# Whole-row transfers in place of split ones, and the Wout conversion moved into the scan, in a transformer layer with linear attention and a mixture of experts

## What was changed

Every split transfer becomes one `dma_start` over whole rows (or over all chunks of a half of the weights), with the same bytes, tiles and waits. The Wout conversion becomes a function, `emit_wout_conv`, that is called for two turns at the end of each of the eight head pairs of the scan instead of in one loop ahead of it; its waits are the same.

```diff
-    def dma2(eng, out_ap, in_ap, sem, cols, nsplit):
-        step = cols // nsplit
-        for k in range(nsplit):
-            t.inc(eng.dma_start(out=out_ap[:, k * step:(k + 1) * step],
-                                in_=in_ap[:, k * step:(k + 1) * step]), sem, 16)
-        return t.count[sem]
...
-        dma2(sync, s_wqcf[:, par * 3 * C:(par + 1) * 3 * C],
-             d_wqkv[i * P:(i + 1) * P, :], dQp[par], 3 * C, 6)
+        t.inc(sync.dma_start(out=s_wqcf[:, par * 3 * C:(par + 1) * 3 * C],
+                             in_=d_wqkv[i * P:(i + 1) * P, :]), dQp[par], 16)
...
-        for k in range(3):
-            t.inc(sync.dma_start(out=d_wqkvb[i * P:(i + 1) * P, k * 2 * KB:(k + 1) * 2 * KB],
-                                 in_=s_wqcb[:, par * 3 * C + k * 2 * KB: par * 3 * C + (k + 1) * 2 * KB]),
-                  dQs[par], 16)
+        t.inc(sync.dma_start(out=d_wqkvb[i * P:(i + 1) * P, :],
+                             in_=s_wqcb[:, par * 3 * C:(par + 1) * 3 * C]), dQs[par], 16)
...
-            dma2(scal, s_cvf[:, par * C:(par + 1) * C], d_wffn[i * P:(i + 1) * P, :],
-                 dEp[par], C, 2)
+            t.inc(scal.dma_start(out=s_cvf[:, par * C:(par + 1) * C],
+                                 in_=d_wffn[i * P:(i + 1) * P, :]), dEp[par], 16)
...
-            for k in range(2):
-                t.inc(scal.dma_start(out=d_wall[i * P:(i + 1) * P, k * KB:(k + 1) * KB],
-                                     in_=s_cvb[:, par * C + k * KB: par * C + (k + 1) * KB]),
-                      dDp[par], 16)
+            t.inc(scal.dma_start(out=d_wall[i * P:(i + 1) * P, :],
+                                 in_=s_cvb[:, par * C:(par + 1) * C]), dDp[par], 16)
...
-                for kk in range(4):
-                    src = d_wqkvb[hf * KB + kk * 2 * P: hf * KB + (kk + 1) * 2 * P,
-                                  colbase:colbase + KB].rearrange("(c p) n -> p c n", p=P)
-                    dst = s_wcg[:, (hf * 8 + 2 * kk) * KB:(hf * 8 + 2 * kk + 2) * KB].rearrange(
-                        "p (c n) -> p c n", n=KB)
-                    t.inc(sync.dma_start(out=dst, in_=src), dWp[hf], 16)
+                src = d_wqkvb[hf * KB:(hf + 1) * KB, colbase:colbase + KB].rearrange(
+                    "(c p) n -> p c n", p=P)
+                dst = s_wcg[:, hf * 8 * KB:(hf + 1) * 8 * KB].rearrange("p (c n) -> p c n", n=KB)
+                t.inc(sync.dma_start(out=dst, in_=src), dWp[hf], 16)
...
-    for i in range(NCH):
-        par = i % 2
-        if i >= 2:
-            t.wait(sync, dv, wo_cvt[i - 2])
-        else:
-            t.wait(sync, pe, qkv_mm_done[(5, 1)])
-        dma2(sync, s_cvf2[:, par * C:(par + 1) * C], d_wout[i * P:(i + 1) * P, :],
-             dQp[par], C, 2)
...
+    woc = {"i": 0}
+
+    def emit_wout_conv(n):
+        for _ in range(n):
+            i = woc["i"]
+            if i >= NCH:
+                return
+            woc["i"] = i + 1
+            par = i % 2
+            if i >= 2:
+                t.wait(sync, dv, wo_cvt[i - 2])
+            else:
+                t.wait(sync, pe, qkv_mm_done[(5, 1)])
+            t.inc(sync.dma_start(out=s_cvf2[:, par * C:(par + 1) * C],
+                                 in_=d_wout[i * P:(i + 1) * P, :]), dQp[par], 16)
+            t.wait(vec, dQp[par], t.count[dQp[par]])
+            if i >= 2:
+                t.wait(vec, dVw[par], wo_st[i - 2])
+            t.inc(vec.tensor_copy(s_cvb2[:, par * C:(par + 1) * C],
+                                  s_cvf2[:, par * C:(par + 1) * C]), dv)
+            wo_cvt[i] = t.count[dv]
+            t.wait(sync, dv, wo_cvt[i])
+            t.inc(sync.dma_start(out=d_woutb[i * P:(i + 1) * P, :],
+                                 in_=s_cvb2[:, par * C:(par + 1) * C]), dVw[par], 16)
+            wo_st[i] = t.count[dVw[par]]
...
         emit_ffn_conv(2)
+        emit_wout_conv(2)
     e_scan_pe = t.count[pe]
+    emit_wout_conv(NCH)
+    e_woutcv_dv = t.count[dv]
```

More of the change, by code:

```diff
@@ L379, in build_program @@
                 t.wait(sync, dv, ln_state["stats_dv"].get(pt - 2, 0))
-            dma2(sync, s_xstr[:, par * C:(par + 1) * C], d_xp[pt * P:(pt + 1) * P, :],
-                 dXp[par], C, 4)
+            t.inc(sync.dma_start(out=s_xstr[:, par * C:(par + 1) * C],
+                                 in_=d_xp[pt * P:(pt + 1) * P, :]), dXp[par], 16)
             x_ev[pt] = t.count[dXp[par]]
@@ L489, in build_program @@
             t.wait(sync, dv, own_stats[tt - 2])
-        dma2(sync, s_xstr[:, par * C:(par + 1) * C], d_x[tt * P:(tt + 1) * P, :],
-             dXp[par], C, 4)
+        t.inc(sync.dma_start(out=s_xstr[:, par * C:(par + 1) * C],
+                             in_=d_x[tt * P:(tt + 1) * P, :]), dXp[par], 16)
         xev = t.count[dXp[par]]
@@ L513, in build_program @@
             t.wait(sync, pe, wcg_user[0])
[L514 to L519, removed]
+            src = d_wqkvb[hf * KB:(hf + 1) * KB, cg * KB:(cg + 1) * KB].rearrange(
+                "(c p) n -> p c n", p=P)
+            dst = s_wcg[:, hf * 8 * KB:(hf + 1) * 8 * KB].rearrange("p (c n) -> p c n", n=KB)
+            t.inc(sync.dma_start(out=dst, in_=src), dWp[hf], 16)
             wcg_ld[hf] = t.count[dWp[hf]]
@@ L738, in build_program @@
                 t.wait(sync, pe, wostr_used[tpi * NCH + i - 2])
-            dma2(sync, s_wostr[:, wpar * C:(wpar + 1) * C], d_woutb[i * P:(i + 1) * P, :],
-                 dGp[wpar], C, 2)
+            t.inc(sync.dma_start(out=s_wostr[:, wpar * C:(wpar + 1) * C],
+                                 in_=d_woutb[i * P:(i + 1) * P, :]), dGp[wpar], 16)
             lev = t.count[dGp[wpar]]
@@ L782, in build_program @@
             t.wait(sync, dv, resid_ev[tt])
[L783 to L786, removed]
+            t.inc(sync.dma_start(out=d_x1[tt * P:(tt + 1) * P, :],
+                                 in_=s_x1t[:, par * C:(par + 1) * C]), dOp[par], 16)
             x1_dma[tt] = t.count[dOp[par]]
@@ L851, in build_program @@
             t.wait(sync, dDp[1], e_ffncv_st[1])
-        dma2(sync, s_out[:, tt * C:(tt + 1) * C], d_x1[tt * P:(tt + 1) * P, :], dS, C, 2)
+        t.inc(sync.dma_start(out=s_out[:, tt * C:(tt + 1) * C], in_=d_x1[tt * P:(tt + 1) * P, :]), dS, 16)
         seed_ev[tt] = t.count[dS]
@@ L874, in emit_wi_load @@
         r0 = e * 3 * M + hc * P
-        dma2(scal, s_wi[:, par * C:(par + 1) * C], d_wall[r0:r0 + P, :], dFp[par], C, 2)
+        t.inc(scal.dma_start(out=s_wi[:, par * C:(par + 1) * C], in_=d_wall[r0:r0 + P, :]), dFp[par], 16)
         r1 = e * 3 * M + M + hc * P
-        dma2(scal, s_wi[:, (2 + par) * C:(3 + par) * C], d_wall[r1:r1 + P, :], dFp[par], C, 2)
+        t.inc(scal.dma_start(out=s_wi[:, (2 + par) * C:(3 + par) * C], in_=d_wall[r1:r1 + P, :]), dFp[par], 16)
         wi_dma[(e, hc)] = (par, t.count[dFp[par]])
@@ L889, in emit_wo_load @@
         r0 = e * 3 * M + 2 * M
[L890 to L895, removed]
+        src = d_wall[r0:r0 + M, cs * KB:(cs + 1) * KB].rearrange("(h p) n -> p h n", p=P)
+        dst = s_wo[:, par * NHC * KB:(par + 1) * NHC * KB].rearrange("p (h n) -> p h n", n=KB)
+        t.inc(sync.dma_start(out=dst, in_=src), dGp[par], 16)
         wo_dma[(e, cs)] = (par, t.count[dGp[par]])
@@ L992, in build_program @@
         t.wait(sync, dv, y_evac[(NE - 1, tt, 1)])
[L993 to L996, removed]
+        t.inc(sync.dma_start(out=d_y[tt * P:(tt + 1) * P, :], in_=s_out[:, tt * C:(tt + 1) * C]),
+              dOp[tt % 2], 16)
     if DEBUG_TAPS:
```

## The program it belongs to

```python
B, N, C = x.shape                      # 2, 4096, 2048
qkv = (x @ Wqkv + bqkv)                # C x 3C
attn = lightning_attn(q, k, v, slopes) # S = decay*S + k^T v, block by block
return out @ Wout + bout               # C x C
...
logits = jnp.dot(xf, w_gate)           # 8 experts, top 2
h0 = ragged_dot(sorted_x, wi_0); h1 = ragged_dot(sorted_x, wi_1)
out_sorted = ragged_dot(silu(h0) * h1, wo)   # M = 1024
...
x = x + attn(layernorm(x)); x = x + ffn(layernorm(x))
```

## Where the time went without the edit

| what | value |
| --- | --- |
| time, median of 2 runs | 6890.92 us (6882.27 to 6899.57) |
| the profiled execution's own time | 6679.68 us |
| its span on the slowest core | 6640.6 us |
| TensorE (PE) busy | 3076.0 us, 46% |
| VectorE (DVE), ScalarE (ACT) busy | 889.3 us, 889.7 us |
| chain that ended last | PE 41%, DMA 25%, ACT 10%, DVE 9%, issue 7% |
| of it, the load of the FFN weights (s_cvf<-wffn_im) | 17% |
| DMA queues: ScalarE's (q10), SyncE's (q1) | 147456 packets, 369.16 MB; 161984 packets, 361.06 MB |
| bytes moved | HBM read 579.10 MB, written 151.01 MB |

### One profiled run, no edit

One profiled execution on the slowest core, in us unless ns is written; L12 is line 12 of the kernel. 1 busy time (PEld: TensorE's weight loads), 2 busy tenths in 40 slices (PEclk: granted clock), 3 DMA queues, 4 the chain that ended last, 5 costly groups with the idle time before them and its releaser, 6 DMA issues.

```text
span 6640.6 us, 40980 instructions; the slowest of 8 cores (6607.8 to 6640.6 us)
## 1 busy us (share of the span) xinstructions
PE 3076.0 (46%) x13620; PEld 1336.0 (20%) x13620; DVE 889.3 (13%) x1577; ACT 889.7 (13%) x2498; POOL 0.2 (0%) x4
## 2 busy tenths in 40 slices
PE   0002044054053053063336771444447888888887
PEld 0001021021021021021112330111113333333333
DVE  1111101101101101101010001222110111111111
ACT  1001003003013012022041000442120000000000
POOL 0000000000000000000000000000000000000000
PEclk9999576576575575575657885556768999999999
DMA  6764632633624524524321115001334111112112
GB/s 180 229 208 151 200 120 93 204 115 106 201 104 136 186 89 146 190 76 158 123 72 54 51 51 164 1 1 57 132 103 140 64 59 63 57 64 70 64 57 76
DMA packets 309643, 732.86 MB, mean 110 GB/s; under 512 B 30616, under 2 KB 30873, under 8 KB 309436
## 3 DMA queue, kind: packets, MB, share of 16 engines
q10 hardware_dynamic: 147456, 369.16, 17.2%
q1 hardware_dynamic: 161984, 361.06, 16.1%
HBM read 579.10 MB, written 151.01 MB: 110 GB/s over the span
## 4 chain that ended last, share of the span: by engine, by line
PE 41%; DMA 25%; ACT 10%; DVE 9%; issue 7%; ACTq 4%; SPq 3%; DVEq 0%
DMA s_cvf<-wffn_im 17%; PE pb L423 4%; PE pb L425 4%; PE pb L970 4%; DVE s_cvb L308 3%; PE pb L972 3%; PE pb L926 3%; PE pb L927 3%; PE pb L929 3%; PE pb L928 3%; PE pb L537 3%; PE pb L539 3%; DMA s_wcg<-wqkvb 3%; DMA s_wqcf<-wqkv 2%; ACTq L313 2%
## 5 line engine op out<-in xcount | busy, mean ns | idle before, releaser
L423 PE MATMUL pb<-s_wcg,s_lnT 128*128 128x512 bf16 x1536 | 612.6, 399 | 1393.2 <-ACT s_kvst L442 1213.3
L425 PE MATMUL pb<-s_wcg,s_lnT 128*128 128x512 bf16 x1536 | 610.1, 397 | 0.0
L352 PE MATMUL pb<-s_ident,s_lntile 128*128 128x128 bf16 x512 | 135.7, 265 | 1015.1 <-ACT s_lntile L342 772.9
L970 PE MATMUL pb<-s_wo,s_inter 128*128 128x512 bf16 x1024 | 397.8, 388 | 244.8 <-DVE s_out L985 208.6
L423 PEld LDWEIGHTS pb<-s_wcg,s_lnT 128*128 128x128 bf16 x1536 | 156.6, 102 | 1600.6 <-issue 1437.3
L308 DVE CAST s_cvb<-s_cvf 128x2048 bf16<-128x2048 f32 x192 | 235.7, 1227 | 1499.9 <-DMA s_cvf<-wffn_im 1499.9
L926 PE MATMUL pb<-s_lnT,s_wi 128*128 128x512 bf16 x1024 | 389.0, 380 | 30.5 <-DMA s_wi<-wall 18.4
L972 PE MATMUL pb<-s_wo,s_inter 128*128 128x512 bf16 x1024 | 397.7, 388 | 0.0
L927 PE MATMUL pb<-s_lnT,s_wi 128*128 128x512 bf16 x1024 | 389.1, 380 | 0.0
L928 PE MATMUL pb<-s_lnT,s_wi 128*128 128x512 bf16 x1024 | 388.9, 380 | 0.0
L929 PE MATMUL pb<-s_lnT,s_wi 128*128 128x512 bf16 x1024 | 388.9, 380 | 0.0
(11 more groups left out here) (124 smaller groups left out, 2853.7 us busy)
## 6 DMA issues: line engine op xcount, KB each, us to landing
s_cvf<-wffn_im ACTq DMA_DIRECT2D x384, 512.0 KB, 5.1
s_wcg<-wqkvb SPq DMA_DIRECT2D x240, 512.0 KB, 8.3
wall<-s_cvb ACTq DMA_DIRECT2D x384, 256.0 KB, 2.5
s_wi<-wall ACTq DMA_DIRECT2D x256, 256.0 KB, 3.4
s_wqcf<-wqkv SPq DMA_DIRECT2D x96, 512.0 KB, 9.3
s_wostr<-woutb SPq DMA_DIRECT2D x128, 256.0 KB, 3.0
s_wo<-wall SPq DMA_DIRECT2D x64, 512.0 KB, 5.9
wqkvb<-s_wqcb SPq DMA_DIRECT2D x48, 512.0 KB, 5.0
```

What stands on the lines that cost most here:

```text
L352: t.inc(ten.transpose(pbankb(bk, P), s_lntile[:, par * C + ch * P: par * C + (ch + 1) * P], s_ident[:]), pe)
L423: ten.matmul(pbank(2 * pt4, 512), lhs, s_wcg[:, i * KB:i * KB + 512], start=st_, stop=False)
L425: ten.matmul(pbank(2 * pt4 + 1, 512), lhs, s_wcg[:, i * KB + 512:(i + 1) * KB], start=st_, stop=False)
L970: ten.matmul(pbank(ybanks[0], 512), lhs, wosl[:, hc * KB: hc * KB + 512], start=st_, stop=sp)
```

## On the chip

Change in run time: -3.7%.

The changed kernel takes 6474.51 us (median of 11 runs, 6406.03 to 6831.28) where the kernel before takes 6892.15 us (median of 10, 6671.07 to 6994.98). Both medians hold executions in which some cores were granted a lower TensorE clock; the comparison leaves those out and gives a ratio of 0.9632, with a 95% interval of 0.9562 to 0.9702. On the 6890.92 us of before that is 6637 us, 254 us less.

A forecast was written before the change was run, and what follows sets the result against it. The prediction took the chain of waits to bound the kernel, with FFN turns bound by latency and transfer. Its terms, 77 + 67 + about 5, near 150 us, took 6890 to 6740 us, range 6610 to 6880 us.

The forecast's parts named there:

- the FFN turn is bound by the wait for its load: FFN weight conversion: turns bound by latency and transfer, VectorE waiting for data; the load holds 17% of the chain, about 1,120 us.
- each issue removed ahead of the load shortens it: FFN weight conversion: one store issue for two takes 0.40 us off each of 192 turns, 77 us.
- The step that failed: FFN weight conversion: the second load issue lies under the transfer of the first half, so nothing was credited for it.
- The Wout term: Wout conversion, moved to head-pair ends: the 127 us TensorE stop becomes about 60 us exposed, so 67 us are gained.
- The Wqkv term: Wqkv conversion: the queue looks already full in a 20.7 us turn, so larger transfers bring up to 0.5 us a turn.
- The other merged transfers: Other merged loads, outside the FFN, Wout and Wqkv conversions: fetched ahead; the sum adds about 5 us beyond 77 and 67.
- The way to slower: FFN loads: one 1 MB transfer lands 1.5 us later in 192 turns, costing 288 us, about 7030 us; slower chance 0.10.

## Looking back

### Why the prediction was right, and which of its terms were too small

The kernel became faster, as forecast, by 254 us (ratio 0.9632) where about 150 us were forecast. The main cause is the conversion of the FFN weights, 192 turns of load, cast and store in a row: from first to last cast it takes 2861 us before and 2720 us after, 141 of the 242 us by which the traces differ. With its transfers alone made whole (one load and one store a turn in place of two and two), and all else as before, it takes 2735 us. The second cause is the Wout conversion, with 69 us; moved alone, with its transfers still split, it gave 58.

- **That the FFN turn is bound by the wait for its load, and that each issue removed ahead of the load shortens it, was right.** A turn is one after the other: cast 1.23 us, store issue, load issue, landing. VectorE still waits 1391.6 us for that load. With the store made one transfer and the load still in two, the 191 steps lost 58 us; the forecast had 77, from 0.40 us a turn. The turn of 7.7 us that the forecast read was one of the shorter ones; the median was 8.51 us.
- **The step that failed: the second load issue was said to lie under the transfer of the first half and to be worth nothing.** With the load made one transfer and the store still in two, the stretch lost 48 us, a quarter of a microsecond in each step. Two halves issued 0.45 us apart ended later than one whole issued with the first: 6.13 us after the first issue, against 5.81. The Trainium skill, "DMA: Bandwidth & Descriptors", section "Rules for kernel authors", says of transfers to two halves of the partitions that they serialize on the same 16 engines and that one transfer should be used. The halves here are of columns, and the trace agrees as far as the pair gained nothing from being two (6.13 us against 5.81). The median turn went from 8.51 to 7.65 us, 0.86 us less, where 0.40 us less was forecast. Sized by the runs, the term is 126 to 141 us in place of 77.
- **The Wout term was right, 67 us forecast and 69 measured, but that the two are so close is luck, as two errors cancelled.** The stop of 134 us between the last QKV matmul and the scan's first value matmul shrank to 7 us. The scan itself grew by 43 us (437.2 to 480.2), 5.4 us for each head pair where 6 to 8 were expected, about 60 us in all. Behind the scan the wait for the first Wout weights grew from 4.6 to 19.4 us, which was not foreseen: the last turn has no scan left to hide under, the load of Wout waits for its store, and the loads of x, fetched early before, are now issued behind it and ahead of the Wout weights on the same queue, which then take 8.5 us to arrive (4364.3 to 4372.8).
- **The Wqkv term was too small, and its reason only half right.** Up to 0.5 us a turn was forecast, from a queue already full; the turn fell from 20.2 to 19.2 us, some 16 us in all. A full queue fits what the six load pieces did: as one load, with the store still in three, the turn took 21.4 us, so merging them brought nothing. But the store ahead of them was on the path: whole, with the load still in six, 19.0 us; and issued behind the load, in its old pieces, 16.2 us.
- **The other merged transfers were forecast at about nothing**; the output projection and the experts are 7 and 9 us shorter. No run isolates them. The 9 us of the experts are there on every core (1611.8 to 1615.9 us from the first to the last of their matmuls, 1621.3 to 1624.0 before); the 7 us are less than the cores differ among themselves.
- **The way to slower, a 1 MB transfer that lands later than the pair, did not happen.** Counted from the first load issue, the whole load landed earlier than the second of the halves did, by 0.3 us.

What stays open: why before the change FFN turns alternated (8.80 us for odd and 8.01 us for even turns, medians, mean of eight cores) and no longer do (7.68 and 7.60). They did not alternate either with all transfers in their old pieces and only the load issued ahead of the store (7.80 and 7.75 us). So four transfers a turn do not by themselves bring it about. With the load alone whole, the longer turns were the even ones on cores 1, 3, 5 and 7 and the odd ones on the other four. It was not tried whether this belongs to the buffer, the address or the queue.

### What to carry to other kernels

In a loop of load, cast and store on one queue, everything issued between the cast and the next load is on the path: count issues there by the turn, the load's own extra pieces included, and put the store behind the next load. Here the order alone, without any merge, brought 205 us, and merging together with the move 284 us, each in one pair of runs against the same single run of before; by the mean spans of the traces it was 155 and 242 us. The two together were not run. Nor was it tried to issue the load a turn earlier still: the load of one turn waits for the cast of the turn before in every kernel here, though there are two load buffers. Work moved into the gaps of another stage should be followed to that stage's end: what had been fetched early may now queue behind it.

### What the runs showed of the hardware

- A store in pieces ahead of a 3 MB load cost far more than its issue: with the store behind the load, the turn fell by 4.0 us, though the store's three issues take 1.56 us. Ahead of a 1 MB load it cost less: 0.54 us a turn, where the load was issued 0.90 us earlier.
- Landing time grew slowly with size: `s_wostr`, the load of the converted Wout, landed 3.0 us after issue in 256 KB pieces and 3.2 us in 512 KB; the FFN store 2.5 us for 256 KB (two in flight) and 2.9 us for 512 KB. These are medians of the issues on the pages of before and after.
- In the Wqkv turns the queues of the slowest core moved 222 GB/s before and 291 GB/s with the order turned, with the same pieces.
